# Edges of a graph layer in full tiles of 128, with the empty tiles of the last supertile passed over

**Profile.** How to read it: one execution, slowest core, us unless ns; L and a number is a source line. 1 busy time by engine, 2 the same in 40 slices (tenths; PEclk the granted TensorE clock), 3 DMA queues, 4 the chain that set the end, 5 groups by cost and what they waited for, 6 DMA issues and landing times. The chain is left out here.

```text
span 2017.3 us, 36173 instructions
## 1 busy us (share of the span) xinstructions
PE 1847.6 (92%) x8866; PEld 1428.9 (71%) x8866; DVE 1424.4 (71%) x3441; ACT 1163.1 (58%) x2243; POOL 1212.0 (60%) x1084
## 2 busy tenths in 40 slices
PE   3799959999999999998999999999999999668677
PEld 2567738888888888886478888888888888535454
DVE  6743348788888888887777778878777777357633
ACT  5323336666666666685267676676676667334322
POOL 0000046777777777776168888888888887443155
PEclk9987879999999999999999999999999999888889
DMA  6133158666666666665466777777777777782142
GB/s 181 46 114 112 52 150 249 201 205 209 199 193 192 199 197 202 205 206 176 150 118 126 151 150 133 151 155 135 143 155 143 139 152 154 168 284 86 74 134 97
DMA packets 216419, 317.06 MB, mean 157 GB/s; under 512 B 63101, under 2 KB 120669, under 8 KB 215966
## 3 DMA queue, kind: packets, MB, share of 16 engines
q0 software_dynamic: 77472, 191.50, 39.1%
q1 hardware_dynamic: 130182, 114.73, 20.0%
q10 hardware_dynamic: 8696, 10.01, 1.6%
HBM read 219.84 MB, written 97.71 MB: 157 GB/s over the span
## 5 line engine op out<-in xcount | busy, mean ns | idle before, releaser
L1727 PE MATMUL edges_pL<-edges_w_hi,edges_hid_hi 128*128 128x512 f32 x1280 | 527.1, 412 | 4.4 <-DVE edges_hid_lo L1465 4.3
L1729 PE MATMUL edges_pL<-edges_w_hi,edges_hid_lo 128*128 128x512 f32 x1280 | 507.1, 396 | 0.0
L1728 PE MATMUL edges_pL<-edges_w_lo,edges_hid_hi 128*128 128x512 f32 x1280 | 506.9, 396 | 0.0
L1217 POOL DMA_INDIRECT sums<-edges_wide,edges_out_at x160 | 272.3, 1702 | 79.0 <-ACT edges_wide L1332 27.2
L1729 PEld LDWEIGHTS edges_pL<-edges_w_hi,edges_hid_lo 128*128 128x128 f32 x1280 | 241.1, 188 | 57.8
L1727 PEld LDWEIGHTS edges_pL<-edges_w_hi,edges_hid_hi 128*128 128x128 f32 x1280 | 241.4, 189 | 52.8 <-DVE edges_hid_lo L1465 5.6
L1728 PEld LDWEIGHTS edges_pL<-edges_w_lo,edges_hid_hi 128*128 128x128 f32 x1280 | 241.8, 189 | 47.1
L1465 DVE TENSOR_TENSOR edges_hid_lo<-edges_hid,edges_hid_hi 128x1024 fp32r<-128x1024 f32 x160 | 196.0, 1225 | 81.1 <-ACT edges_hid_hi L1309 80.7
L1436 DVE TENSOR_TENSOR edges_first<-edges_pF,keep_tables 128x512 f32<-128x512 f32 x320 | 218.6, 683 | 32.2 <-PE edges_pF L1699 20.1
L1279 ACT ACTIVATE edges_square<-edges_first 128x512 bf16<-128x512 f32 x320 | 200.1, 625 | 53.5 <-DVE edges_first L1436 51.3
L1224 POOL DMA_INDIRECT logits<-edges_out,edges_out_at x160 | 188.8, 1180 | 57.4 <-issue 48.2
(11 more groups left out here) (409 smaller groups left out, 3624.4 us busy)
## 6 DMA issues: line engine op xcount, KB each, us to landing
edges_drow<-dst_rows SPq DMA_DIRECT2D x80, 256.0 KB, 6.3
keep_ef<-in_edge_attr SPq DMA_DIRECT2D x80, 250.0 KB
tokens<-edges_clear SPq DMA_DIRECT2D x40, 262.0 KB
tokens<-edges_clear SPq DMA_DIRECT2D x40, 260.0 KB
sums<-keep_tables SPq DMA_DIRECT2D x2, 2992.0 KB, 10.7
outp_sums<-sums SPq DMA_DIRECT2D x20, 272.0 KB, 5.9
late_room<-in_L_ffn_W SPq DMA_DIRECT2D x8, 512.0 KB, 11.5
tokens_w<-in_L_ffn_W SPq DMA_DIRECT2D x8, 512.0 KB, 8.8
```

What stands on the lines that cost most here:

```text
L1217: pool.indirect_dma_start(out=dram.sums[t % SUM_TABLES], out_offset=where, in_=sum_out[:, t, :], in_offset=None, compute_op=ALU.add).then_ ...
L1727: pe.matmul(pL[t % 2][:, :], hi, w2_hi[:, c, :], start=(c == 0), stop=False)
L1728: pe.matmul(pL[t % 2][:, :], hi, w2_lo[:, c, :], start=False, stop=False)
L1729: mm = pe.matmul(pL[t % 2][:, :], lo, w2_hi[:, c, :], start=False, stop=(c == KC - 1))
```

**Timings so far.**

| what | value |
|---|---|
| time, median of 3 runs | 2020.43 us (2016.43 to 2023.04) |
| profiled execution: its time, its span | 2019.03 us, 2017.3 us |
| busy share of the span: TensorE, VectorE, ScalarE, GpSimd | 92%, 71%, 58%, 60% |
| second-layer matmuls, first and last start | 296.2 us, 1748.2 us |
| TensorE busy in 500 to 600 us and in 1300 to 1400 us | 100.00 us, 99.81 us |
| GpSimd busy in the same stretches | 77.42 us, 80.50 us |
| VectorE product with the query (L1533), sum over heads (L1539), each | about 0.68 us, 0.675 us |
| ScalarE square (L1279), hidden chunk (L1301), rounding (L1309), each | 0.625 us, 0.778 us, 1.045 us |
| scatter of sums (L1217), gather of exponentials (L1197), each on GpSimd | 1.702 us, 1.009 us |

**Computes.**

```python
def _mlp(x, W1, b1, g, be, W2, b2):
    hdn = x @ W1 + b1
    hdn = _ln(hdn) * g + be
    return jax.nn.relu(hdn) @ W2 + b2
# x: (1250, 512); src, dst: (20000,), dst sorted; edge_attr_128: (20000, 128); h = layernorm(x)
kv_in = jnp.concatenate([h[src], edge_feat], axis=-1)
k = _mlp(kv_in, hk_...).reshape(-1, NH, HEAD)         # 16 heads of 32
v = _mlp(kv_in, hv_...).reshape(-1, NH, HEAD)
q = _mlp(h, hq_...).reshape(-1, NH, HEAD)
logits = jnp.sum(q[dst] * k, axis=-1) / np.float32(np.sqrt(HEAD))
mx = jax.ops.segment_max(logits, dst, num_segments=N)
ex = jnp.exp(logits - mx[dst])
den = jax.ops.segment_sum(ex, dst, num_segments=N)
m = (ex / den[dst])[..., None] * v
out = jax.ops.segment_sum(m, dst, num_segments=N).reshape(N, OUT)
out = _mlp(jnp.concatenate([out, h], axis=-1), no_...)
x = x + out + h
x = x + ffn(layernorm(x))                             # routed: one of 8 experts for each row
```

**Patch.** There are 156 tiles of 128 edges and one of 32; the three tiles after it are all padding, with source 0 and destination 1250, so the last supertile of each net holds one tile of work. Every engine skips the padding tiles and only raises the semaphore that it would have raised. The key net's gathers and logit scatters still run for padding tiles; the value net's do not. The index loads at the start are six in place of four, four of them after a wait for two GpSimd constants. One more pair of supertiles of each net is written out instead of being in the loop.

```diff
-EDGE_ROWS = 125
-PADS = P - EDGE_ROWS
-EDGE_TILES = EDGES // EDGE_ROWS
+FULL_TILES = EDGES // P
+REST = EDGES - FULL_TILES * P
 SUPER = 4
-SUPERS = EDGE_TILES // SUPER
+SUPERS = -(-EDGES // (2 * SUPER * P)) * 2
+EDGE_TILES = SUPERS * SUPER
...
         @block.scalar
         def _(act):
-            for half in range(2):
-                for i, name in ((1, "dst"), (0, "src")):
-                    act.dma_start(rows_i[:, half, i, :],
-                                  w[name].rearrange("(h t p) -> h t p", h=2, p=EDGE_ROWS)[half]).then_inc(idx_in, 16)
+            for i, name in ((1, "dst"), (0, "src")):
+                act.dma_start(rows_i[:, 0, i, :], w[name][0:HALF * P].rearrange("(t p) -> t p", p=P)).then_inc(idx_in, 16)
+            act.wait_ge(consts, 2)
+            for i, name in ((1, "dst"), (0, "src")):
+                act.dma_start(rows_i[0:FULL_TILES - HALF, 1, i, :],
+                              w[name][HALF * P:FULL_TILES * P].rearrange("(t p) -> t p", p=P)).then_inc(idx_in, 16)
+                act.dma_start(rows_i[FULL_TILES - HALF:FULL_TILES - HALF + 1, 1, i, 0:REST],
+                              w[name][FULL_TILES * P:EDGES].rearrange("(t p) -> t p", t=1)).then_inc(idx_in, 16)
...
+def passed_over(eng, sem, value):
+
+    awaits(eng, sem, value)
+    eng.sem_inc(sem, 1)
...
-            with eng.Fori(2, PAIRS - 2) as i:
+            with eng.Fori(2, PAIRS - 3) as i:
                 pair(i, "k")
-            for i in (PAIRS - 2, PAIRS - 1):
+            for i in (PAIRS - 3, PAIRS - 2, PAIRS - 1):
                 pair(i)
...
+        def is_last(i, s):
+
+            return isinstance(i, int) and (i % PAIRS, s) == (PAIRS - 1, 1)
+
+        def is_padding(i, s, t):
+            return t > 0 and is_last(i, s)
+
+        def edges_of(i, s):
+            return slice(0, P if is_last(i, s) else EDGES4)
...
             def gather_side(i, s, net, t):
                 j = 2 * i + s
+                if is_padding(i, s, t) and net == "v":
+                    return
...
             def scatter(i, s, net, t):
                 j = 2 * i + s
+                if is_padding(i, s, t) and net == "v":
+                    return
...
             def multiply_query(i, s, net, t):
                 n = SUPER * (2 * i + s) + t
+                if is_padding(i, s, t):
+                    return passed_over(dve, second_used, n)
...
             def turn(i, s, net, c):
                 j = 2 * i + s
                 pe.wait_ge(normed, SUPER * (j + 1))
                 awaits(pe, hid_ready, KC * j + c - 1)
-                for t in range(SUPER):
+                for t in range(1 if is_last(i, s) else SUPER):
...
             def second_layer(i, s, net, t):
                 n = SUPER * (2 * i + s) + t
+                if is_padding(i, s, t):
+                    return passed_over(pe, second_done, n)
```

More of the change, by code:

```diff
@@ L78 @@
 GONE = 4096
-assert NODE_TILES * NODE_ROWS == NODES and EDGE_TILES * EDGE_ROWS == EDGES and SUPERS * SUPER == EDGE_TILES
+assert NODE_TILES * NODE_ROWS == NODES and FULL_TILES == EDGE_TILES - SUPER and REST > 0
 assert SUM_ROWS >= NODES + P and GONE > NODES
@@ L250, in pick @@
     def pick(self, dve, g):
-        link, tiles, R = self.link, self.group(g), EDGE_ROWS
+        link, tiles, R = self.link, self.group(g), P
         dve.wait_ge(self.looked, self.TURNS * (g + 1))
@@ L282, in count_group @@
             t = g * self.BANK + k
-            mm = pe.matmul(self.pC[g % 2][0:self.HIGH, k * self.LOW:(k + 1) * self.LOW], self.high[0:EDGE_ROWS, t, :],
-                           self.low[0:EDGE_ROWS, t, :], start=True, stop=True)
+            mm = pe.matmul(self.pC[g % 2][0:self.HIGH, k * self.LOW:(k + 1) * self.LOW], self.high[0:P, t, :],
+                           self.low[0:P, t, :], start=True, stop=True)
         mm.then_inc(self.counted, 1)
@@ L295, in turn @@
         for t in range(self.TURN):
-            mm = pe.matmul(self.pT[0:self.HIGH, t * EDGE_ROWS:(t + 1) * EDGE_ROWS],
-                           self.high[0:EDGE_ROWS, k * self.TURN + t, :], self.ident_b[0:EDGE_ROWS, 0:EDGE_ROWS], start=True, stop=True)
+            mm = pe.matmul(self.pT[0:self.HIGH, t * P:(t + 1) * P],
+                           self.high[0:P, k * self.TURN + t, :], self.ident_b[0:P, 0:P], start=True, stop=True)
         mm.then_inc(self.turn_done, 1)
@@ L312, in look_up @@
                 at = ((k - first) * self.TURN + t) * self.LOW
-                to = self.pL[0:EDGE_ROWS, at:at + self.LOW]
+                to = self.pL[0:P, at:at + self.LOW]
                 pe.matmul(to, self.turned[k % 2][:, t, :], self.base_hi[:, :, k * self.TURN + t], start=True, stop=False)
@@ L331, in prepare @@
         ZERO_AT = (4, 6)
+        PAD_FROM = (FULL_TILES - HALF) // 32 * 32
         nets = "qkv"
@@ L378, in prepare @@
         whole_e = {"v": room[:, 2 * KC * D:2 * KC * D + D], "k": room_b[:, KC * D:KC * D + D]}
-        rows_i = q_norm[0:HALF, 0:4 * EDGE_ROWS].bitcast(I32).rearrange("t (h i p) -> t h i p", h=2, i=2)
+        rows_i = q_norm[0:HALF, 0:4 * P].bitcast(I32).rearrange("t (h i p) -> t h i p", h=2, i=2)
         rows = ranks.picked[0:HALF, :, :].rearrange("t b l -> t (b l)").rearrange("t (h i p) -> t h i p", h=2, i=2)
-        pad_i = first[0:HALF, 0:2 * P].bitcast(I32).rearrange("t (h p) -> t h p", h=2)
         x_in = [m.sem(f"x_in{n}") for n in range(T)]
@@ L486, in _ @@
         def _(pool):
-            for half in range(2):
-                pool.iota(pad_i[:, half, :], [[1, P]], base=NODES - EDGE_ROWS + PADS * HALF * half,
-                          channel_multiplier=PADS).then_inc(consts, 1)
+            for i, pad in enumerate((0, NODES)):
+                pool.iota(rows_i[PAD_FROM:HALF, 1, i, :], [[0, P]], base=pad, channel_multiplier=0).then_inc(consts, 1)
+                pool.wait_ge(consts, i + 1)
             pool.memset(keep.ident[:, :], 0.0).then_inc(pool_own, 1)
@@ L705, in _ @@
             dve.wait_ge(consts, 2)
-            dve.wait_ge(idx_in, 64)
-            link(dve.memset(rows[:, :, 0, :], 0.0))
-            link(dve.tensor_copy(rows[:, :, 1, :], pad_i[:, :, :]))
+            dve.wait_ge(idx_in, 6 * 16)
             for i in range(2):
-                dve.tensor_copy(rows[:, :, i, 0:EDGE_ROWS], rows_i[:, :, i, :]).then_inc(rows_ready, 1)
+                dve.tensor_copy(rows[:, :, i, :], rows_i[:, :, i, :]).then_inc(rows_ready, 1)
             dve.wait_ge(rows_ready, 2)
-            dve.wait_ge(consts, 4)
             take_indices()
@@ L1023, in rolled @@
             pair(PAIRS)
-            with eng.Fori(PAIRS + 1, 2 * PAIRS - 2) as i:
+            with eng.Fori(PAIRS + 1, 2 * PAIRS - 3) as i:
                 pair(i, "v")
-            for i in (2 * PAIRS - 2, 2 * PAIRS - 1, 2 * PAIRS):
+            for i in (2 * PAIRS - 3, 2 * PAIRS - 2, 2 * PAIRS - 1, 2 * PAIRS):
                 pair(i)
@@ L1052, in load_ef @@
                 j = 2 * i + s
-                row = (2 * in_net(i, net) + s) * (SUPER * EDGE_ROWS)
+                row = (2 * in_net(i, net) + s) * EDGES4
                 awaits(sp, ef_turned, j - 1)
-                sp.dma_start(ef[s][0:EDGE_ROWS, :, :],
-                             w["edge_attr_128"][bass.ds(row, SUPER * EDGE_ROWS), :].rearrange("(t p) f -> p t f", t=SUPER))\
+                if is_last(i, s):
+                    sp.dma_start(ef[s][0:REST, 0, :], w["edge_attr_128"][FULL_TILES * P:EDGES, :]).then_inc(ef_in[s], 16)
+                    return
+                sp.dma_start(ef[s][:, :, :], w["edge_attr_128"][bass.ds(row, EDGES4), :].rearrange("(t p) f -> p t f", t=SUPER))\
                   .then_inc(ef_in[s], 16)
@@ L1165, in _ @@
             for t in range(SUPER):
-                sp.wait_ge(out_done[t], 16 * 2 * SUPERS)
+                sp.wait_ge(out_done[t], 16 * (2 * SUPERS - (t > 0)))
             for b in range(SUPER):
@@ L1176, in gather_table @@
                 j = 2 * i + s
-                if isinstance(i, int) and j < 2:
+                if isinstance(i, int) and j < 2 or is_padding(i, s, t) and net == "v":
                     return
@@ L1275, in squares @@
                 n = SUPER * (2 * i + s) + t
+                if is_padding(i, s, t):
+                    return passed_over(act, squared, n)
                 act.wait_ge(first_ready, n + 1)
@@ L1289, in normalise @@
                 j = 2 * i + s
+                if is_padding(i, s, t):
+                    return passed_over(act, normed, SUPER * j + t)
                 act.wait_ge(rstd_ready, j + 1)
@@ L1300, in hidden @@
                 awaits(act, hid_lo_ready, 2 * j - 1 + c // 2)
-                act.activation(hid[:, c, :], pH[c % 2][:, :], ACT.Relu, bias=be_col[net][:, c:c + 1],
+                edges = edges_of(i, s)
+                act.activation(hid[:, c, edges], pH[c % 2][:, edges], ACT.Relu, bias=be_col[net][:, c:c + 1],
                                scale=g_col[net][:, c:c + 1]).then_inc(hid_ready, 1)
@@ L1308, in split_hidden @@
```

(24 more changed lines are left out.)

8 lines of the change are left out of this document (3 added, 5 removed).

**Effect.** New time over old: 0.9883, so faster.

| | before | after |
|---|---|---|
| median, beside each other | 2021.74 us (2016.43 to 2023.19, 4 runs) | 1998.5 us (1991.24 to 2006.94, 4 runs) |
| profiled execution: time, span | 2019.03 us, 2017.3 us | 1991.24 us, 1989.5 us |

The ratio is 0.9883, with a 95% interval of 0.9859 to 0.9907: 23 us faster. The profiled execution of after is the fastest of its four, so its span shows more of a gain (28 us) than the median. Of the kernels cut down to their preparation, told further on, executions more than 1.5% above the quickest of the same kernel stay in the medians, and the quickest of each are given beside them.

The account below looks back on a forecast made before the run. TensorE was taken to set the pace in both edge stages, with scatters holding back the value net's end. Key net -6.7, value net -11.5 and prologue +1 gave -17 us, hence 2003 us, range 1996 to 2010.

Parts of the forecast that it names:

- Value net, predicted 11.5 us: End of the value net: three scatters and two gathers go, last scatter at 1746 to 1747 us instead of 1757.99.
- index load behind the expert weights: End of the value net: this load, then the scatters one another, hold back the scatters; last two supertiles' scatters span 21.5 us.
- TensorE's wait of 3.52 us: End of the value net: this TensorE wait was to disappear, within the 11.5 us gain.
- Key net, predicted 6.7 us: End of the key net: skipped padding tiles save 3.2 us before the last step and 3.5 us in it.
- TensorE's, VectorE's and ScalarE's shares of the last three steps: Key net end: TensorE drops 2.1, about 1.1, 8.6 us; VectorE and ScalarE work leaves the last step 10.5 to 11.
- Preparation, predicted 1 us longer: Prologue: waiting for a GpSimd constant and issuing two more index loads loses about 1 us.
- each instruction of a tile as long as it was: All tiles: cutting at 128 instead of 125 leaves instruction lengths unchanged, so only skipped tiles save time.
- The strongest way to the other side: Key net: eight-odd repeated-row padding transfers take 3 us longer each, softmax starts late, about 2027 us; slower given 0.02.

**Why the prediction of 2003 us was nearly met, and where its steps missed.**

The prediction was 17 us less than before (6.7 in the key net, 11.5 in the value net, 1 lost in the preparation). The kernel took 1998.5 us, 23 us less than before, ratio 0.9883 (0.9859 to 0.9907): inside the range of 1996 to 2010 us, but with one step of the wrong sign, one mostly given back behind its stage, one too small, and one stage left out. That the sum came within 5 us is in part luck, as these errors partly cancel (8 us and 3 us too little gain in the preparation and the value net, 4 us and 3 us too much in the key net and the node output).

**Main cause: the three value tiles that are passed over.** With padding passed over in the value net alone the kernel took 1998.79 us, with none passed over 2015.24 us: 16.4 us of the 23. The profiles show 14.6 us of it in the value stage itself (735.0 against 749.6 us from the first value product to the last scatter of sums; between the kernels before and after it is 13.6 us). VectorE's first value product and GpSimd's last scatter of sums, with none passed over and then with the value net's padding passed over:

```profile
1006.44 0.69 DVE L1606 TENSOR_TENSOR edges_weighted<-edges_pL,edges_expo 128x512 f32<-128x512 f32 x1 [1.42 <-PE edges_pL L1783]
...
1756.04 1.55 POOL L1242 DMA_INDIRECT sums<-edges_wide,edges_out_at  x1 [2.18 <-DMA sums<-edges_wide,edges_out_at]
```

```profile
999.75 0.69 DVE L1606 TENSOR_TENSOR edges_weighted<-edges_pL,edges_expo 128x512 f32<-128x512 f32 x1 [1.42 <-PE edges_pL L1783]
...
1734.75 1.55 POOL L1242 DMA_INDIRECT sums<-edges_wide,edges_out_at  x1 [2.02 <-issue]
```

In the middle of the value stage TensorE was busy 99.8% of the time, and four tiles there took it 18.7 us (second-layer matmuls from 1198.16 to 1216.89 us in the changed kernel). Three tiles are then 14 us, so about all of their TensorE time came off.

**Value net, predicted 11.5 us: the fewer scatters right, the size too small.** The prediction said that the tail was held back by scatters and by an index load behind the expert weights, that three of the last eight scatters and TensorE's wait of 3.52 us would go, and that the last scatter would come 11.5 us sooner. From the first scatter of the last two supertiles to the last one it is 21.5 to 22.1 us in the four profiles with value tiles kept and 11.2 to 11.8 in the three with them passed over. That is 10.1 us between before and after (21.5 and 11.4). TensorE's wait shrank to 1.01 us but did not go. What the sum undersized is what lies ahead of that stretch: its first scatter came 3.5 us sooner as well (725.1 us after the first value product in place of 728.6), and 10.1 + 3.5 is the 13.6 us by which the value stage shrank. The loads of the expert weights, issued two supertiles before the end, begin 693.4 us after the first value product in place of 698.9, and the wait in front of the stretch, put down to the index load, fell from 4.77 to 3.54 us. But in other profiles with and without the tiles that wait is put down to the copy of a sum or to an earlier scatter. So the index load's part in the tail is not shown.

**Key net, predicted 6.7 us: right up to the logits, wrong behind them.** The last key logits came 7.5 us sooner (646.0 after the first second-layer matmul in place of 653.5, between two kernels that differ in nothing else), as TensorE's, VectorE's and ScalarE's shares of the last three steps had been added up. But the prediction took it for granted that the whole softmax would move with the logits. It did not: from the logits to their use in the softmax it is 14.3 to 15.7 us in the four profiles without key tiles passed over, and 19.0 and 20.2 us in the two with (16.0 in a third, where four gathers are held back). Passing over the key tiles alone was worth 3.9 us between medians (2011.33 against 2015.24 us), which is within the spread of the runs; in the profiles it is 7.5 us less 4.5, some 3 us. On top of the value net the times are too scattered to tell (1998.5 us, 1991.24 to 2006.94, against 1998.79). What took it back is DMA. The last stretches of 20 us before the last key logits, and one of 2 us just at them, first of the kernel before and then of after (busy us and instructions of TensorE, its loads, VectorE, ScalarE and GpSimd; granted clock, DMA share, GB/s):

```profile
928.00:948.00 20.00, 17.23 (x84) 13.63 (x82) 17.47 (x43) 9.85 (x18) 9.87 (x9) 1.00 0.39 111
946.00:948.00 2.00, 0.00 (x0) 0.00 (x0) 1.97 (x3) 0.63 (x1) 0.00 (x0) 1.00 0.08 15
```

```profile
906.00:926.00 20.00, 13.38 (x68) 10.51 (x67) 16.44 (x48) 11.21 (x25) 15.24 (x15) 0.92 0.83 230
924.00:926.00 2.00, 0.00 (x0) 0.00 (x0) 1.84 (x7) 0.74 (x1) 1.21 (x2) 0.50 0.77 292
```

Before, the DMA engines had run dry when the last logits came (share 0.08) and GpSimd stood idle; after, the gathers, scatters and clears of the shortened steps are still moving (0.77). The padding tiles' transfers in the key net are among them; whether they matter was not tested. The last logits' first scatter waits 2.20 us for an earlier one to land and so starts 1.56 us after the logits in place of 1.10; the load of all logits is issued 9.5 us after them in place of 7.4, and lands 9.4 us after its issue in place of 6.8.

The gathers beside this load are four of the value net's table, issued by GpSimd behind the last scatters of logits in both kernels. What changed is how many of them go ahead of the load. GpSimd's gathers and the load's issue by SyncE (SPq), before and then after:

```profile
954.32 2.88 POOL L1183 DMA_INDIRECT keep_tables<-first_layer_v,keep_src_at  x1 [0.31 <-issue]
955.49 0.32 SPq L1144 DMA_DIRECT2D late_room<-logits  x1
957.50 0.96 POOL L1183 DMA_INDIRECT keep_tables<-first_layer_v,keep_src_at  x1 [0.30 <-issue]
```

```profile
932.82 0.98 POOL L1200 DMA_INDIRECT keep_tables<-first_layer_v,keep_src_at  x1 [0.30 <-issue]
934.10 0.96 POOL L1200 DMA_INDIRECT keep_tables<-first_layer_v,keep_src_at  x1 [0.30 <-issue]
935.37 0.95 POOL L1200 DMA_INDIRECT keep_tables<-first_layer_v,keep_src_at  x1 [0.31 <-issue]
935.70 0.32 SPq L1161 DMA_DIRECT2D late_room<-logits  x1
```

In the four profiles without key tiles passed over one gather goes ahead of the load, and it lands after 6.8 to 7.2 us; in the two with, three go ahead, and it lands after 9.4 and 9.6. Why the first gather takes GpSimd 2.9 to 3.1 us in the one group and 1.0 in the other is not known. VectorE's first use of the load, and its wait for it, in before, in after, and in the changed kernel with four table gathers held back behind the load:

```profile
962.38 0.32 DVE L1592 COPY late_room<-late_room 128x160 f32<-128x160 f32 x1 [2.15 <-DMA late_room<-logits]
```

```profile
945.14 0.33 DVE L1638 COPY late_room<-late_room 128x160 f32<-128x160 f32 x1 [3.41 <-DMA late_room<-logits]
```

```profile
946.39 0.33 DVE L1639 COPY late_room<-late_room 128x160 f32<-128x160 f32 x1 [1.00 <-DMA late_room<-logits]
```

With the gathers held back the load landed after 7.0 us and the softmax began 16.0 us after the logits in place of 19.0; that kernel took 1992.21 us, ratio 0.9854 (0.9828 to 0.9879), an interval that overlaps the changed kernel's, so it is the profile that shows this part, not the time. The gathers are issued by GpSimd and the load by SyncE. The Trainium skill, page "DMA: Bandwidth & Descriptors", section "Issuing engines are not separate DMA queues", says that DMAs from the scalar, sync and gpsimd engines run on the same 16 DMA engines and interleave; these numbers agree.

**Preparation, predicted 1 us longer: it is 7 us shorter.** The index loads did arrive later (the first use of the indices on VectorE at 8.97 in place of 7.28 us), but the first node's query was added no later (51.33 in place of 51.53 us), so that by then nothing of the delay was left. The timeline of VectorE before and then after:

```profile
7.28 0.49 DVE L710 CAST keep_tables<-prep_q_norm 80x250 f32<-80x250 int32 x2
...
51.53 0.68 DVE L661 TENSOR_TENSOR prep_first<-prep_pF_q,prep_b_q 125x512 f32<-125x512 f32 x1
```

```profile
8.97 0.49 DVE L710 CAST keep_tables<-prep_q_norm 80x256 f32<-80x256 int32 x2 [8.97 <-DMA prep_q_norm<-in_src]
...
51.33 0.68 DVE L663 TENSOR_TENSOR prep_first<-prep_pF_q,prep_b_q 125x512 f32<-125x512 f32 x1
```

What the prediction called neutral ("each instruction of a tile as long as it was") holds in the edge stages and not in the look-ups of the preparation. There a transposed tile of bf16 one-hot columns is loaded into TensorE as the stationary operand 320 times, with 125 columns before and 128 after. The preparation alone took 282.6 us before and 275.67 us after; with only these look-ups put back to 125 columns (their results and VectorE's picking from them with 125 rows) the new preparation took 285.79 us against 273.25. The Trainium skill, page "TensorE: Matmul & The Clock Gate", section "Weight-path perf modes", says that a fast weight load is on when the number of weights is 128 and the input type is not FP32; this agrees with the rows, where 128 columns load in 0.111 us and 125 in 0.137 (medians).

Directly that saves little at full clock: the look-ups start every 0.057 to 0.059 us either way. It saves where the granted clock is 0.50 (1.2 GHz), with 0.055 us in place of 0.107 from one to the next. In the profiles of the two preparations with 125 and 128 columns loaded, the groups of look-ups, with the transposes between them, add up to 54.5 and 49.7 us on TensorE. That is 4.8 of the 5.5 us between these two executions (281.0 and 275.5 us). The medians are 12.5 us apart. One thing the record shows beside it: the mean granted clock was 0.832 to 0.844 in the five executions with 125 columns and 0.858 to 0.890 in the seven with 128. So part of the gain may come through the clock of everything else in the preparation; which of the two is the cause of the other, and how much it is worth, no run shows.

**Node output, not in the prediction: 2 to 5 us longer.** In both profiles of the kernel before it took 159.7 us, in all five with the new tiles 162.1 to 164.4. Its code did not change. In each of the five one tile's transposed attention came 11.6 or 12.6 to 12.7 us after that of the tile before it, where it had come after 9.9. Why was not tested.

**The strongest way to the other side** (the key net's gathers of repeated padding rows take 3 us longer each, so that the softmax starts late: 2027 us) did not come: the last key logits came 7.5 us sooner, and the key tables' gathers took 995 ns each on GpSimd against 981 before.

The terms, by profiles except the first: preparation -7 (medians of the two alone), key -7.5 and +4.5, value -14.6, node output +3. That is -21.6 us, against 23 us between the medians.

**What to carry to other kernels.**

Price a passed-over tile stage by stage, and follow it to the next thing that waits: where TensorE sets the pace, about all its time comes off (14 us for three tiles here), but a stage that ends in a burst of transfers gives back what those transfers now share. After such a cut look for transfers that aren't urgent ahead of the one that is; holding four gathers back behind one load moved that load's landing from 9.4 to 7.0 us. And when a tile goes from 125 to 128, look at every matmul whose stationary operand is the tile: a full 128 columns of bf16 load faster than 125 (0.111 against 0.137 us here).

**What was not expected of the hardware.**

- A stationary operand of 40 x 128 bf16 loads faster than one of 40 x 125: 0.111 against 0.137 us in the median. At a granted clock of 0.50 the narrow one takes 0.23 us and the full one 0.12, which is hardly more than at full clock. With 320 such loads the preparation took 285.79 us with the narrow ones and 273.25 with the full ones, at a mean granted clock that was also lower with the narrow ones (0.832 to 0.844 against 0.858 to 0.890).
- A load of 1600 KB landed 6.8 to 7.2 us after its issue with one gather of table rows issued just ahead of it, 9.4 and 9.6 us with three, and 7.0 with none.
- Two executions of the same kernel began their edge stage at 296.2 and 290.6 us, with a granted clock of 0.81 and 0.90 in 150 to 175 us, while the key stage behind it was 651.9 us in both.
